# Score maxima turned on VectorE in blocks of 32 by 32 instead of by TensorE, with block 0's later weights moved

### What does this kernel compute?

```python
xn = _layernorm(x)                                    # x: (4, 1024, 256) float32
q, k, v = xn @ wq + bq, xn @ wk + bk, xn @ wv + bv    # 16 query heads of 16, 2 key/value groups
q, k = rotary(q) * hd ** -0.5, rotary(k)
scores = einsum('bqhd,bkhd->bhqk', q, k_exp) * hd ** -0.5
attn = softmax(scores, axis=-1)
att_out = einsum('bhqk,bkhd->bqhd', attn, v_exp).reshape(b, s, d) @ wo + bo
hidden = silu(xn @ W1.T) * (xn @ W3.T)                # 1024 wide
ffn_out = fwht(hidden) @ W2.T                         # Walsh-Hadamard transform, then down to 256
out = x + att_out + ffn_out
```

### What was edited?

Maxima: the ring entry MT is gone. A group's last unit is followed, one unit apart each, by three steps on VectorE: the reduce to the maxima, done twice (into a float32 tile and into a float32r tile); their difference as second term; and one transpose in 32 x 32 blocks of the 128 x 32 tile of both terms. The turned tile has 4 blocks of partitions (128 queries by 32), so that placing takes 8 transfers instead of 4.

Block 0: up chunks 4 to 7 run in periods 4, 6, 8 and 10; the second half of the up weights is loaded later in the queue, and its two casts come after early chunk 2. Raw weights are laid out by half. The orders within the kinds of period are changed, and kinds that fall away or come new are taken out or put in.

```diff
-LATER = (0, 1, 4, 7)
+LATER = (4, 6, 8, 10)
...
-    if p == 2:
-        return ("MT", i, 0, 1), 1
...
-    if p == 6:
-        return ("MT", i, 1, 0), 1
-    if p == 10:
-        return ("MT", i, 1, 1), 1
-    if p == 14 and i + 1 < NIT:
-        return ("MT", i + 1, 0, 0), 1
...
         elif kind in ("DN", "DNo"):
+            scores(0)
             first(0)
-            scores(0)
             first(1)
             sums_before()
+            own(0)
             scores(1)
-            own(0)
             first(1)
...
-        if u == STEPS + 1:
-            piece(("MT", 0, 0, 0), 0, 0)
...
             def place_maxima(i, a, f):
-                sp.wait_ge(*freed(("MT", i, a, f)))
-                for r in range(ROWT):
+                sp.wait_ge(m_turned, 4 * i + 2 * a + f + 1)
+                for b in range(P // VW):
                     for c in range(MROWS):
-                        to = GRP * r + SROWS + c
-                        sp.dma_start(qh[2 * a + f][to:to + 1, :, :].bitcast(F32).rearrange("a h (t n) -> a (h t) n", n=P),
-                                     mturned[f][r * PAIRS * HT:(r + 1) * PAIRS * HT, c, :].bitcast(F32)
-                                     ).then_inc(mrows_in[2 * a + f], 16)
+                        to = qh[2 * a + f][SROWS + c:P:GRP, :, :].bitcast(F32).rearrange("r h (t b q) -> r (h t) b q", t=HT, q=VW)
+                        at = VW * b + NMAX * c
+                        sp.dma_start(to[:, :, b, :], mturned[f][at:at + NMAX, :]).then_inc(mrows_in[2 * a + f], 16)
...
             swap_keys(1)
-            load_weights(1)
             store_queries(0)
...
             load_queries(0, 0, 1)
+            load_weights(1)
             store_turned(1)
...
             weights_lo(pool, nc.gpsimd, 0)
             weights2_lo(0)
-            weights_lo(pool, nc.gpsimd, 1)
             for c in range(EARLY):
                 multiply_early(c)
...
+                if c == 2:
+                    weights_lo(pool, nc.gpsimd, 1)
...
             for c in range(EARLY):
                 gate_early(c)
+                if c == 2:
+                    weights_hi(1)
...
-                nc.vector.tensor_reduce(negmax[a][:, f, :], negpart[a][:, f, :, :, :, :].rearrange("p r h t e -> p (r h t) e"),
-                                        AX.X, ALU.min).then_inc(m_comb, 1)
+            def combine(i, a, f, step):
...
+                    nc.vector.tensor_reduce(negmax[f][:, :], src, AX.X, ALU.min).then_inc(m_comb, 1)
+                    nc.vector.tensor_reduce(mparts[f][:, 0, :], src, AX.X, ALU.min).then_inc(m_comb, 1)
+                if step == 1:
+                    dve.wait_ge(m_comb, 2 * (n + 1))
+                    nc.vector.tensor_tensor(mparts[f][:, 1, :], negmax[f][:, :], mparts[f][:, 0, :].bitcast(F32),
+                                            ALU.subtract).then_inc(m_parts, 1)
+                if step == 2:
+                    dve.wait_ge(m_parts, n + 1)
+                    if n > 1:
+                        dve.wait_ge(mrows_in[(n - 2) % 4], N_ROWS * ((n - 2) // 4 + 1))
+                    nc.vector.transpose(mturned[f][:, :], mparts[f][:, :, :].bitcast(F32).rearrange("p c n -> p (c n)")
+                                        ).then_inc(m_turned, 1)
...
-            def turned(i, a, f):
-                slot = RING[("MT", i, a, f)][0]
-                dve.wait_ge(*filled(("MT", i, a, f)))
...
-                src = two(slot)[0:NMAX, 0, 0:P]
-                nc.vector.tensor_copy(mturned[f][:, 0, :], src).then_inc(mt_hi, 1)
-                dve.wait_ge(mt_hi, 4 * i + 2 * a + f + 1)
-                nc.vector.tensor_tensor(mturned[f][:, 1, :], src, mturned[f][:, 0, :].bitcast(F32),
-                                        ALU.subtract).then_inc(ring_free[slot], 1)
...
-                if kind == "MT":
-                    i, q, f = a
-                    pe.wait_ge(m_comb, 4 * i + 2 * q + f + 1)
-                    m = pe.transpose(bank[0:NMAX, 0, 0:P], negmax[q][:, f, :], ident[:, :])
```

More of the change, by code:

```diff
@@ L120, in kind_of @@
     main, extra = main_entry(i, p), extra_entry(i, p)
+    if i == 0 and p < 2:
+        return (main[0] if main else "No") + "st"[p]
     if not main:
@@ L124, in kind_of @@
         return main[0] + "z"
-    if i == 0 and p < 2:
-        return main[0] + "st"[p]
-    turned = extra and extra[0][0] in ("MT", "VT") or i == 0 and main[0] == "QK"
+    turned = extra and extra[0][0] == "VT" or i == 0 and main[0] == "QK"
     return main[0] + ("x" if turned else "") + ("o" if p % 4 == 0 and main[0] != "XT" else "")
@@ L170, in walk_iteration @@
             first(1)
-            own(2, 3)
+            own(2)
+            scores(2)
+            own(3)
             first(1)
-            scores(2)
             sums(i, 2 * p)
@@ L191, in walk_iteration @@
             sums(i, 2 * p)
+        elif kind == "WO":
+            scores(0)
+            first(1)
+            own(0)
+            scores(1)
+            scores(2)
+            first(1)
+            own(1, 2, 3)
+            first(1)
+            sums_before()
+            first(0)
+            sums(i, 2 * p)
+            scores(3)
         elif kind == "XT":
@@ L195, in walk_iteration @@
             scores(0)
+            sums_before()
             scores(1)
-            sums_before()
             first(0)
@@ L210, in walk_iteration @@
             sums_before()
-            scores(3)
+            own(0)
             first(1)
-            own(0, 1, 2, 3)
+            own(1, 2, 3)
             first(1)
             sums(i, 2 * p)
+            scores(3)
             extra()
@@ L219, in walk_iteration @@
             first(0)
-            sums_before()
             scores(1)
             first(1)
+            sums_before()
             scores(2)
             first(0)
+            first(1)
+            scores(3)
             sums(i, 2 * p)
-            scores(3)
+        elif kind == "WOx":
             first(1)
-        elif kind in ("UPx", "UPxo"):
             scores(0)
-            first(0)
+            own(0, 1)
+            scores(1)
             first(1)
+            own(2, 3)
             sums_before()
-            scores(1)
-            own(0)
             scores(2)
             first(1)
[L237 to L267, removed]
             first(0)
@@ L271, in walk_iteration @@
             scores(3)
[L272 to L284, removed]
         elif kind == "QKx":
@@ L291, in walk_iteration @@
             scores(2)
+            first(1)
+            own(0, 1)
+            sums(i, 2 * p)
+            first(1)
             scores(3)
+            own(2, 3)
             first(1)
-            own(0, 1, 2, 3)
-            first(1)
-            sums(i, 2 * p)
             extra()
@@ L309, in walk_iteration @@
             scores(3)
-        elif kind == "UPs":
-            own(0, 1)
+        elif kind == "UPxo":
+            first(1)
             scores(0)
+            own(0)
+            scores(1)
+            sums_before()
             first(1)
[L314 to L318, removed]
+            own(1)
             scores(2)
-            sums(i, 2 * p)
-            first(1)
             scores(3)
             first(1)
-        elif kind == "UPt":
-            own(0, 1)
+            sums(i, 2 * p)
+            own(2)
+            first(1)
+            own(3)
+            extra()
+        elif kind == "Nos":
             scores(0)
+            scores(1)
+            first(0)
+            scores(2)
             first(1)
-            own(2)
+            first(0)
             sums_before()
+            sums(i, 2 * p)
+            scores(3)
+            first(1)
+        elif kind == "Not":
+            scores(0)
+            first(0)
             scores(1)
-            own(3)
-            first(1)
+            first(0)
             scores(2)
-            sums(i, 2 * p)
             first(1)
@@ L337, in walk_iteration @@
             first(0)
-        elif kind == "Nx":
-            scores(0)
-            first(0)
             sums_before()
[L342 to L345, removed]
             sums(i, 2 * p)
-            first(1)
-            extra()
-            scores(3)
         elif kind == "DNz":
             scores(0)
+            scores(1)
+            scores(2)
+            own(0)
+            scores(3)
+            own(1, 2)
             sums_before()
-            scores(1)
-            own(0)
-            scores(2)
             sums(i, 2 * p)
-            scores(3)
-            own(1, 2, 3)
+            own(3)
 def walk_opening(piece, weights2):
@@ L475, in build @@
         negpart = [sb(f"negpart{n}", [P, QB, ROWT, PAIRS, HT, 2]) for n in range(2)]
-        negmax = [sb(f"negmax{n}", [P, QB, NMAX]) for n in range(2)]
-        mturned = [sb(f"mturned{f}", [NMAX, MROWS, P], F32R) for f in range(QB)]
+        negmax = [sb(f"negmax{f}", [P, NMAX]) for f in range(QB)]
+        mparts = [sb(f"mparts{f}", [P, MROWS, NMAX], F32R) for f in range(QB)]
+        mturned = [sb(f"mturned{f}", [P, VW]) for f in range(QB)]
```

(97 more changed lines are left out.)

96 lines of the change are left out of this document (15 added, 81 removed).

### What does the profiler show before the change?

One profiled execution on the slowest core, in us unless ns is written; L12 is line 12 of the kernel. 1 busy time (PEld: TensorE's weight loads), 2 busy tenths in 40 slices (PEclk: granted clock), 3 DMA queues, 4 the chain that ended last, 5 costly groups with the idle time before them and its releaser, 6 DMA issues.

```text
span 1123.8 us, 19515 instructions
## 1 busy us (share of the span) xinstructions
PE 1043.1 (93%) x7636; PEld 554.5 (49%) x7636; DVE 775.5 (69%) x902; ACT 706.8 (63%) x1336; POOL 346.7 (31%) x300
## 2 busy tenths in 40 slices
PE   4888989999999999999999999999999999999997
PEld 3553434544554445644555445544555444544444
DVE  5785576767776677767777677766777767776733
ACT  4255664747766577666776577665775667566773
POOL 4453630044310634125320633207330222102310
PEclk9996997999999999999999999999999999999999
DMA  8850261411342240511333133521105103410001
GB/s 229 200 162 1 83 135 44 88 47 57 84 97 70 96 117 17 118 57 48 93 68 96 53 104 73 106 69 50 48 9 116 33 25 85 97 31 16 11 7 48
DMA packets 62380, 84.02 MB, mean 75 GB/s; under 512 B 16376, under 2 KB 31608, under 8 KB 62288
## 3 DMA queue, kind: packets, MB, share of 16 engines
q1 hardware_dynamic: 60736, 80.74, 28.5%
q10 hardware_dynamic: 1552, 2.03, 0.6%
HBM read 54.97 MB, written 22.51 MB: 69 GB/s over the span
## 4 chain that ended last, share of the span: by engine, by line
PE 75%; DVE 9%; ACT 8%; issue 3%; DMA 3%; SPq 1%; POOL 0%; DVEq 0%; POOLq 0%; ACTq 0%
PE ps L1629 18%; PE ps L1572 16%; PE ps L1616 15%; PE ps L1523 12%; PE ps L1584 8%; DVE negpart L1357 6%; ACT work L1114 5%; PE ps L1501 3%; PE ps L1538 3%; ACT hid_p L1103 1%; DMA xn<-in_x 1%; DMA xf<-xn_parts 1%; PE ps L1544 1%; DMA qk_parts<-qe 1%; DVE y L1339 1%
## 5 line engine op out<-in xcount | busy, mean ns | idle before, releaser
L1357 DVE TENSOR_REDUCE negpart<-ps 128x2 f32<-128x1024 f32 x512 | 617.7, 1222 | 265.3 <-PE ps L1523 263.9
L1114 ACT ACTIVATE work<-ps 128x512 f32<-128x512 f32 x1024 | 550.9, 605 | 257.9 <-PE ps L1616 254.8
L1616 PE MATMUL ps<-qh,kb 50*128 50x512 f32 x1024 | 278.5, 460 | 27.6 <-ACT work L1114 27.4
L1629 PE MATMUL ps<-work,vb 128*32 128x512 f32 x2048 | 279.0, 617 | 1.1 <-ACT work L1114 1.0
L1523 PE MATMUL ps<-kb,qh 48*128 48x512 f32 x1024 | 249.8, 451 | 18.7 <-DVE negpart L1357 9.6
L1616 PEld LDWEIGHTS ps<-qh,kb 50*128 50x128 f32 x1024 | 124.1, 188 | 228.1 <-ACT work L1114 177.5
L1572 PE MATMUL ps<-xf,w_p 64*128 64x512 f32 x1536 | 211.7, 398 | 2.5 <-ACT hid L1099 1.6
L1523 PEld LDWEIGHTS ps<-kb,qh 48*128 48x128 f32 x1024 | 105.0, 188 | 125.6 <-DVE negpart L1357 78.2
L1572 PEld LDWEIGHTS ps<-xf,w_p 64*128 64x128 f32 x1536 | 145.8, 186 | 38.2 <-ACT hid L1099 4.7
L970 POOL TENSOR_TENSOR hid_p<-hid,hid_p 128x512 fp32r<-128x512 f32 x64 | 82.3, 1286 | 241.2 <-ACT hid_p L1103 241.2
L966 POOL TENSOR_TENSOR hid<-hid 128x512 f32<-128x512 f32 x60 | 77.1, 1285 | 123.2 <-DVE hid L1329 118.9
(11 more groups left out here) (126 smaller groups left out, 494.7 us busy)
## 6 DMA issues: line engine op xcount, KB each, us to landing
xf<-xn_parts SPq DMA_DIRECT2D x32, 512.0 KB, 7.7
qh<-qk_parts SPq DMA_DIRECT2D x192, 64.0 KB, 3.3
xn_parts<-xt SPq DMA_DIRECT2D x14, 512.0 KB, 3.4
y<-in_x SPq DMA_DIRECT2D x8, 512.0 KB, 4.9
attnt<-osum SPq DMA_DIRECT2D x124, 32.0 KB, 2.0
recips<-recip_rows SPq DMA_DIRECT2D x120, 32.0 KB, 1.8
xn<-in_x SPq DMA_DIRECT2D x7, 512.0 KB, 5.2
qk_parts<-qe SPq DMA_DIRECT2D x14, 256.0 KB, 2.6
```

Of the source, the lines that this page charges most:

```text
L1114: nc.scalar.activation(prob[(ITSTEPS * i + j) % NPROB][:, h, :], ps[:, 4 + u % 3, :], ACT.Exp, scale=SCALE).then_inc(exp_done, 1)
L1357: nc.vector.tensor_reduce(negpart[a][:, f, :, h, t, e], two(slot), AX.X, ALU.max, negate=True).then_inc(ring_free[slot], 1)
L1616: pe.matmul(ps[:, 4 + u % 3, :], kb[i % 2][rows, kt * P:(kt + 1) * P], qh[2 * a + f][rows, h, :], start=True, stop=True).then_inc(s2_done, 1)
L1629: m = pe.matmul(ps[VW * h:VW * (h + 1), 7, :], vb[b % 2][g][:, kt, :], prob[(ITSTEPS * i + j) % NPROB][:, h, :], start=(kt == 0), stop=(kt ...
```

### What were the times without the change?

| | |
|---|---|
| time, median of 3 | 1125.93 us |
| profiled execution, own time | 1125.57 us |
| its span in the profile | 1123.8 us |
| busy: TensorE, VectorE, ScalarE, GpSimd | 93%, 69%, 63%, 31% |
| TensorE in 0 to 110 us | 82.26 us of 110, granted clock 0.89 |
| TensorE in 250 to 375, 375 to 500, 500 to 625, 625 to 750 us | 120.33, 121.34, 120.45, 120.78 us of 125, granted clock 1.00 |
| VectorE, ScalarE in 500 to 625 us | 90.04, 84.79 us of 125 |

### What was expected?

Behind the opening TensorE was taken as the bound. From 1125.9 us, 9 for transposes, 1 for the ring and 3 for the store of the first queries came off: 1113 us, between 1102 and 1124 us.

### Faster or slower?

Run time went down by 4.0%.

The changed kernel takes 1082.28 us (median of 4 runs, 1075.6 to 1084.86), the kernel before 1124.07 us (4 runs): a ratio of 0.9603, 95% interval 0.9560 to 0.9647, or about 42 us. The forecast was 1113 us, 1102 to 1124. The profiled execution took 1075.6 us (span 1073.8 us), the fastest of the four, so that a comparison of the two traces shows some 8 us more than the medians do: the spans differ by 50.0 us (1123.8 and 1073.8), of which 1.8 us lie before the first exponential, 19.6 in block 0 (iteration 0), 28.4 in the six iterations behind it and 0.1 in the last.

What follows compares the result with a forecast made beforehand.

Steps and rivals of the forecast that it cites:

- What the change takes off TensorE should come off the end almost whole.: Behind the opening, TensorE busy 96 to 97% from 250 to 750 us was taken as the bound, so its savings shorten the run.
- Transposes 9 us: On TensorE, removing 32 transposes of the maxima at 281 ns each was to save 9.0 us in all.
- 1 us for 32 places in the ring: In the ring, 32 places that score units had to wait behind fall away; put at 1 us saved.
- The reordered pieces: In the case for a slower kernel, these give back the 9 us saved by the transposes; no gain was counted for them.
- The adverse case: Eight transfers per group, a quarter of 32 groups late, transposes' 9 us given back: 1143 us; slower by over 0.5% got 0.08.
- The store of the first queries, 3 us: In the opening's chain, this 7.58 us store no longer shares with the second half of the up weights: 3 us back.
- Moving chunks 4 to 7 shifts work and doesn't lessen it: nothing.: Within block 0, running these chunks later was said to shift TensorE work without lessening it: 0 us gained.
- VectorE's price: On VectorE, the new reduce, subtraction and turn were to cost at most 0.2 us more for each of 32 groups.

### Why was the prediction right and wrong?

The direction was right and the size was not: 11 to 13 us were forecast and 42 us came. The main cause of the outcome is the order of the pieces, which the forecast put at nothing as a gain. With the maxima on VectorE and block 0's chunks and weights moved, but every order as before, the kernel took 1111.8 us; with the rewritten orders on top it took 1082.3 us, so 29.5 of the 42 us hang on them. About half of these, 14.4 us, came when the periods that had held a transpose went back to the plain old order of their kind (1097.4 us), and 15.1 us from the rewritten orders. The orders need the removal in turn: with the transposes still on TensorE they are worth some 12 us (1116.5 us with block 0's move alone, 1104.8 us with the changed kernel's transposes put back).

- **"What the change takes off TensorE should come off the end almost whole."** This is the step that failed, and with it the rewritten orders, which stood in the sum at nothing. It rested on matmuls that were busy 96 to 97% of the middle. With the transposes taken out alone, the middle iterations stayed at 129.7 us: none of the 1.1 us of transposes in each came off. The 4.5 us that the whole change took off an iteration came from two places. Before, TensorE was idle 4.6 us of an iteration's 129.7, four times the price of its transposes; the changed kernel leaves 2.5 us. The rest lay inside the busy time: the same 942 matmuls or so are busy 124.9 us in the old orders and 122.7 us in the new ones, so that part of the busy time, as the profile counts it, is not work. In 500 us of the middle the weight loads were busy 51% before (256.98 us) and 53% after. The Trainium skill, page Perfetto Trace Analysis, section Identifying the Most-Contended Engine, says that matmul busy share is a poor measure of how close TensorE is to its limit, and that the share of the weight loads is one of the two to use instead. This trace agrees on the first point: there was room for 4.5 us an iteration under a busy share of 96%. How much room there was, the 51% does not tell either.
- **Transposes 9 us, and 1 us for 32 places in the ring.** The sum of the two is near what the removal brought in the old orders (11.0 us), but by luck: the trace has that gain in block 0 and not in the middle, and at a like granted clock only some 4 us of it are left (a line through the times and mean granted clocks of the runs, read at 0.980: 1125 us before, 1121 us with the maxima change alone). The 1 us for the ring was not far off for the kernel before, where the matmuls of score units waited 0.5 us in all for VectorE's copies and their weight loads 2.8 us over the whole execution. The old orders kept that wait away; that they were longer for it is what the 14.4 us above suggest. In the new orders the wait shows. The changed kernel with its transposes put back through the ring took 1104.8 us, 22.5 us more; with 32 transposes of the same size that no engine drains it took 1087.5 us, 5.2 us more. So there the handover is the larger part, some 17 us by the medians and 12 us by the middle iterations (127.6 and 126.1 us, eight times 1.5 us): the transpose waits for VectorE to empty a slot, and the next score unit waits for VectorE's two copies, 1.10 us from the sums to that unit where the undrained transpose cost 0.25 us. The place of the transposes that were put back was chosen for that run, and another place may cost less.
- **The reordered pieces were only seen as a danger.** The adverse case let them give back the transposes' 9 us. In the middle, the old up periods with a transpose took 9.8 us beside 6.5 to 7.8 us of their neighbours; that was in the profile, and a table by period would have shown it. They took 9.8 and 10.0 us without the transpose too, so the order made them long. After the change the up periods, but for the last, run at an even 7.6 us. Waits of score products for ScalarE that show on TensorE in 250 to 750 us are 10.6 us before and 2.2 us after. Which of the swaps within an order does it was not tried.
- **The store of the first queries, 3 us.** The forecast was that this store gets faster when the second half of the up weights no longer loads beside it. Mechanism and size were right there: the store went from 7.58 to 4.40 us on the chain, and the load behind it started 2.7 us earlier (it starts at 43.3 and 43.4 us in the two traces without the move, at 40.3 to 41.5 us in the seven with it). That the opening ends earlier by it is not shown. The first exponential came 1.8 us earlier in this pair of traces (77.2 and 75.4 us), but in the six other runs with this move between 75.7 and 82.4 us; in the one at 75.7 us the granted clock stayed at its upper level until 77 us, in the later ones it had been at its lower level for a stretch from about 45 us.
- **"Moving chunks 4 to 7 shifts work and doesn't lessen it: nothing."** Wrong. With block 0's move alone the kernel took 1116.5 us, 7.6 us less, and some 7 us less at a like granted clock (1118 for 1125 us at 0.980, read in the same way). The store explains up to 3 us. Periods 0 to 2 of block 0 lost 11.1 us, and the later periods got 6.2 us of chunk work back, which fits two chunks taken out of a stretch that ran partly at TensorE's lower level (granted clock 0.65 from 80 to 110 us before) and done in one at 1.00.
- **The adverse case, eight transfers landing late,** did not happen. Each took 495 ns of the queue, not 639, and the score products waited 0.3 us for them in 250 to 750 us. VectorE's price lay inside its bound: 770 ns a group instead of 735, where up to 0.2 us more was forecast.

What stays open: which swap of the orders gives the gain, and whether the change itself moves the granted clock. The ten runs with the maxima change alone had a mean of 0.987, where 21 runs of the kernel before, timed beside them, had 0.981. There was one trace of each kernel, and the stretches at the lower level differ from trace to trace.

### What carries over to other kernels?

A small operation that passes through a shared PSUM slot has a handover: it waits for the slot to be emptied and makes the next user wait for the drain. An order can be written so that nothing waits for it, and then its price can stand in that order; here, in orders that were not written for it, it was 12 to 17 us against 5 us of TensorE's own time. A matmul busy share of 96% doesn't say that nothing can be gained on TensorE: set the idle time of one stage beside what the change removes, compare the lengths of like stages, and look at a stage that is longer than its neighbours. When a piece leaves an order that was written around it, the order has to be looked at anew, or the gain stays where it is: taken out alone, the transposes moved the middle iterations by nothing.

### What did the runs show of the hardware that was not expected?

- The transposed tile of 128 x 32 float32 took VectorE 202 ns in blocks of 32 x 32, less than the copy of 16 partitions x 128 from PSUM before (271 ns).
- A DMA issue that covers 16 rows of 128 bytes took the queue 495 ns, where one of 8 rows of 512 bytes took 639 ns: twice the issues, but 1.5 times the queue's time.
- A transpose of 0.28 us by its record moved the unit behind it by 0.25 us where nothing had to drain it, and by 1.10 us where VectorE had to.
- The same 942 matmuls or so of an iteration were busy 124.9 us in one order and 122.7 us in another, both at a granted clock of 1.00.
